# Expert stage of a transformer block: up and gate products with the weights held still in TensorE

## The chip, the cores and the metric

The kernel runs on one core of one Trainium2 chip. A core has TensorE (matrix products, results to PSUM), VectorE, ScalarE and GpSimd (which share the on-chip memory SBUF), SyncE (here it only issues transfers) and 16 DMA engines. The metric is the device time of one execution in microseconds (us); less is better.

## What is computed

Input x has 16 sequences of 256 tokens with 256 features, fp32: 4096 tokens in all. After a layer norm two branches run on the normalised rows: windowed attention with 16 heads of 128 (rotary positions, a window of 64), and a mixture of 16 experts, two per token, with one shared expert. The output is x + attention * silu(mixture).

```python
xn = _layernorm(x, axis=-1)
s = _L0_attn_ref(xn, L0_attn_w_qkv, L0_attn_w_o)
...
logits = flat @ router_w.T
_, topk_idx = jax.lax.top_k(logits + router_bias, TOPK)
...
for e in range(N_EXPERTS):
    h = jax.nn.silu(flat @ Wu[e]) * (flat @ Wg[e])
    out = out + combine[:, e:e + 1] * (h @ Wd[e])
...
g = _silu(_L0_ffn_ref(xn, ...))
x = x + s * g
```

The part that matters here is the loop over the experts: for each token and each of its two experts, two products of 256 by 128 (up and gate), silu(up) * gate, and one product of 128 by 256 (down).

## The kernel before

The program has four stages. Stage A normalises the rows, transposes them and computes the router's logits. Stage B, beside the shared expert, chooses two experts for each token and builds a table: the 8192 token and expert pairs are sorted by expert and padded, so that they fill 80 *slots* of 128 rows (`ST` = 80), each of one expert. `slot_i` holds the token numbers of each slot and `eid_i` the expert of each slot. Stage C, the expert stage, works through the slots. Stage D is attention, eight turns of 32 units; it also combines the branches.

Each engine runs its own program, in order; engines wait for each other by semaphores. The order in stage C is written out by hand, as `slot_step` on each engine: step t does a piece of several slots, so that they overlap. `runs(t, lag)` says whether the piece with that lag is done in step t; `UG` = 2, `HT` = 3 and `DN` = 5 are the lags of the up and gate products, of the transpose of the hidden tile, and of the down product.

- GpSimd gathers the 128 token rows of a slot (256 fp32 features each, one row per partition) from memory with an indirect transfer into one of eight buffers `xs` (line 462). It does so eight slots ahead, as soon as TensorE has transposed the slot that had the buffer (`c_tx`), and every fourth time it copies four columns of `slot_i` first (line 459).
- TensorE in step t: up and gate products of slot t-2 (line 1234), the token transposes of slot t (line 1225), the down product of slot t-5 (line 1245), the transpose of the hidden tile of slot t-3 (line 1249). Its loop over the slots is unrolled, and it reads the expert of each slot from `eid_i` into a register (line 1214).
- ScalarE: Silu of the up half (line 636), copy of the transposed tokens to `xsT` (line 639), copy of the result to `yc` (line 643). SyncE stores `yc` (line 384).
- VectorE: the product of Silu and gate into `hc` (line 943), and the copy of its transpose into `hcT` (line 947).
- Every fourth step ScalarE and VectorE also split a piece of 512 columns of the attention weights into a high and a low part (lines 656 and 964), and after step 7 the two halves of the first token group (lines 646 and 952), for stage D.

All expert weights lie in SBUF, in `we`: for each expert and each half c of the 256 features 128 up columns and 128 gate columns, then the down weights. In the up and gate products the transposed tokens are the operand that is held still in TensorE, and the 256 weight columns move through, at an address from the register. The result has the tokens on the partitions. The down product needs the hidden tile with the features on the partitions, which is what line 1249 and its copy are for. An fp32 product is two passes in the profile, each with a weight load of its own; a transpose is one.

Of the kernel before, what the change touches and what calls it, by code (L numbers as in the profile page):

```python
# [26 lines left out]
ALU = mybir.AluOpType  # L27
ACT = mybir.ActivationFunctionType
AX = mybir.AxisListType.X

P = 128
D = 256
DC = D // P
# [9 lines left out]
E = 16  # L43
F = 128
# [6 lines left out]
UG, HT, DN = 2, 3, 5  # L51
YR = CU // 2
ST = SLOT_TILES
# [4 lines left out]
WE_LOADS = 6  # L58
WD = E * DC * 2 * F
# [49 lines left out]
def wait(eng, sem, value):  # L109

    if not isinstance(value, int) or value > 0:
        eng.wait_ge(sem, value)


def wait_apart(eng, sem, value, carrier):


    eng.wait_ge(sem, value)
    if not isinstance(value, int):
        eng.sem_inc(carrier, 1)  # L120


def build(nc, x, consts_keep, consts_route, small, we, wqkv, wv, wo, out):
# [6 lines left out]
    m = {}  # L130
    s = {}
    with ctx:
        def sb(scope, name, shape, dt=F32):
            t = scope.enter_context(nc.sbuf_tensor(name, shape, dt))
            m[name] = t
            return t
# [94 lines left out]
        with ExitStack() as c:  # L231
            m["slot_cur"] = [sb(c, f"slot_cur{i}", [P, CU // 2], I32) for i in range(2)]
            m["xs"] = [sb(c, f"xs{i}", [P, D]) for i in range(CU)]
            m["xsT"] = [sb(c, f"xsT{i}", [P, DC, P]) for i in range(2)]
            m["silc"] = [sb(c, f"silc{i}", [P, F]) for i in range(2)]
            m["hc"] = [sb(c, f"hc{i}", [P, F]) for i in range(2)]
            m["hcT"] = [sb(c, f"hcT{i}", [P, P]) for i in range(2)]
            sb(c, "place_of_p", [P, 1792])
            m["yc"] = [sb(c, f"yc{i}", [P, D]) for i in range(YR)]
        with ExitStack() as d:  # L240
            m["rot"] = [sb(d, f"rot{i}", [P, GT]) for i in range(2)]
# [10 lines left out]
        bank = [ctx.enter_context(nc.psum_tensor(f"bank{i}", [P, 512], F32)) for i in range(8)]  # L252

        for n in (
            "pool_carrier dve_carrier sp_carrier act_carrier "

            "keep_in route_in small_in small_hi small_lo we_in qkv_in x_in0 x_in1 x_in2 x_in3 a_stat a_aggr a_rstd a_norm0 a_norm1 "
            "a_xT a_raw a_rt a_rtev a_lg xn_out0 xn_out1 xn_out2 xn_out3 xT_out0 xT_out1 "

            "sx_in0 sx_in1 a_xhi a_xlo a_ug a_sil a_h a_hhi a_hlo a_y a_yev ys_out0 ys_out1 "  # L260

            "b_const b_chain b_eq b_oi b_sub b_exp b_both b_cnt b_cntb b_cum b_eid b_row b_oh b_mm b_tab b_end "

            "c_cur c_x0 c_x1 c_x2 c_x3 c_x4 c_x5 c_x6 c_x7 c_tx c_xT c_ug c_sil c_h c_ht c_hT c_y c_yev y_out0 y_out1 y_out2 y_out3 "

            "w_in0 w_in1 w_in2 w_in3 w_hi w_lo xx_in xx_hi xx_lo d_init d_proj d_qs d_cos d_sin d_rope d_v d_ve d_s d_max d_exp d_rc d_pn d_t d_te "
            "d_pv d_ahi d_alo d_o d_ofree d_cur d_g sh_in d_y d_tanh d_gate xr_in d_out out_st").split():
            s[n] = ctx.enter_context(nc.semaphore(n))
# [10 lines left out]
        def runs(t, lag):  # L279

            return not isinstance(t, int) or lag <= t < ST + lag

        def y_stored(n, r):


            return n * (CU // YR) + (r - DN) // YR + ((r - DN) % YR == YR - 1)
# [233 lines left out]
        def _(act):  # L520
# [111 lines left out]
            def slot_step(t, r, n):  # L632
                q = r % 2
                if runs(t, UG):
                    act.wait_ge(s["c_ug"], t - UG + 1)
                    nc.scalar.activation(m["silc"][q][:, :], bank[2 + q][:, 0:F], ACT.Silu).then_inc(s["c_sil"], 1)
                if runs(t, 0):
                    act.wait_ge(s["c_tx"], t + 1)
                    nc.scalar.copy(m["xsT"][q][:, :, :].rearrange("p c n -> p (c n)"), bank[q][:, 0:D]).then_inc(s["c_xT"], 1)
                if runs(t, DN):  # L640
                    wait(act, y_out[(r - DN) % YR], 16 * y_stored(n, r))
                    act.wait_ge(s["c_y"], t - DN + 1)
                    nc.scalar.copy(m["yc"][(r - DN) % YR][:, :], bank[6 + (r - DN) % 2][:, 0:D]).then_inc(s["c_yev"], 1)
# [4 lines left out]
            for t in range(CU):  # L648
                slot_step(t, t, 0)

            def slot_turn(n):
                for r in range(CU):
                    slot_step(n * CU + r, r, n)
                    if r % YR == 1:
                        i = r // YR
                        nc.scalar.copy(qkv_part(n * 2 + i - 2)[0], m["qkv_raw"][:, bass.ds((n * 2 + i - 2) * 512, 512)]).then_inc(s["w_hi"], 1)
# [79 lines left out]
        def _(dve):  # L736
            tt, ts, stt = nc.vector.tensor_tensor, nc.vector.tensor_scalar, nc.vector.scalar_tensor_tensor
# [129 lines left out]
            c, n, k = m["endsA"], m["endsB"], 1  # L867
            while k < E:
                step(tt(n[:, pad:pad + E], c[:, pad:pad + E], c[:, pad - k:pad - k + E], ALU.add))
                c, n, k = n, c, k * 2  # L870
# [63 lines left out]
            for k, t in enumerate((m["t1"], m["t2"])):  # L934
                last = tt(m["w12"][:, k, :], t[:, :], m["tsum"][:, :], ALU.mult)
            last.then_inc(s["b_end"], 1)


            def slot_step(t, r):
                q = r % 2  # L940
                if runs(t, UG):
                    dve.wait_ge(s["c_sil"], t - UG + 1)
                    tt(m["hc"][q][:, :], bank[2 + q][:, F:2 * F], m["silc"][q][:, :], ALU.mult).then_inc(s["c_h"], 1)
                if runs(t, HT):
                    q = (r - HT) % 2
                    dve.wait_ge(s["c_ht"], t - HT + 1)
                    nc.vector.tensor_copy(m["hcT"][q][:, :], bank[4 + q][:, 0:P]).then_inc(s["c_hT"], 1)

            def group_lo(g, c):
                dve.wait_ge(s["xx_hi"], DC * g + c + 1)  # L950
# [3 lines left out]
            for t in range(CU):  # L954
                slot_step(t, t)
# [49 lines left out]
            for t in range(ST, ST + HT):  # L1005
                slot_step(t, t - ST)
# [4 lines left out]
            for par in range(2):  # L1011
                last = nc.vector.memset(m["p"][par][:, 128:192], 0.0)
# [68 lines left out]
        def _(pe):  # L1081
            mm = nc.tensor.matmul
# [129 lines left out]
            def experts(t, n):  # L1212

                _, values = nc.values_load_multi_w_load_instructions(
                    m["eid_i"][0:1, bass.ds(t, n)], engines=[mybir.EngineType.PE], min_val=0, max_val=E - 1,
                    skip_runtime_bounds_check_because="stage B bounds the table's values by E - 1, and none is below 0")
                return values


            def slot_transposed(t, r, n):  # L1220
                if runs(t, UG):
                    pe.wait_ge(s["c_xT"], t - UG + 1)
                pe.wait_ge(c_x[r], 16 * (n + 1))
                for c in range(DC):
                    last = nc.tensor.transpose(bank[r % 2][:, c * P:(c + 1) * P], m["xs"][r][:, c * P:(c + 1) * P], m["ident"])  # L1225
                last.then_inc(s["c_tx"], 1)

            def slot_step(t, r, n, e, transposed=False):

                q = r % 2  # L1230
                if runs(t, UG):
                    pe.wait_ge(s["c_xT"], t - UG + 1)
                    for c in range(DC):
                        last = mm(bank[2 + q][:, 0:2 * F], m["xsT"][q][:, c, :],  # L1234
                                  m["we"][:, bass.ds(e[t - UG] * (DC * 2 * F) + c * 2 * F, 2 * F)], start=c == 0, stop=c == DC - 1)
                    last.then_inc(s["c_ug"], 1)
                    if t - UG + 1 < ST:
                        e.extend(experts(t - UG + 1, 1))
                if runs(t, 0) and not transposed:
                    slot_transposed(t, r, n)  # L1240
                if runs(t, DN):
                    q = (r - DN) % 2
                    pe.wait_ge(s["c_hT"], t - DN + 1)
                    wait(pe, s["c_yev"], t - DN - 1)
                    mm(bank[6 + q][:, 0:D], m["hcT"][q][:, :], m["we"][:, bass.ds(e[t - DN] * D + WD, D)], start=True, stop=True).then_inc(s["c_y"], 1)  # L1245
                if runs(t, HT):
                    q = (r - HT) % 2
                    pe.wait_ge(s["c_h"], t - HT + 1)
                    nc.tensor.transpose(bank[4 + q][:, 0:P], m["hc"][q][:, :], m["ident"]).then_inc(s["c_ht"], 1)  # L1249

            e = list(experts(0, 1))
            for t in range(ST):
                slot_step(t, t % CU, t // CU, e)
# [39 lines left out]
            def first_values(j):  # L1293
                wait(pe, s["d_ve"], j)
                for c in range(DC):
                    last = values(m["xb"][0], 0, j, c, c == 0, c == DC - 1)
                last.then_inc(s["d_v"], 1)
# [13 lines left out]
            scores(0, 0, 0)  # L1311
            first_values(2)
            first_values(3)
            for n in ("c_hT", "c_yev"):
                pe.wait_ge(s[n], ST)
            pe.wait_ge(s["w_lo"], QKV_PIECES + 1)

# [107 lines left out]
```

## Time and profile before

| | us |
|---|---|
| three timed runs | 1360.48, 1364.56, 1365.01 |
| their median | 1364.56 |
| the profiled execution | 1361.61 |
| its span, first to last instruction | 1359.8 |
| TensorE busy in it | 1323.9 |
| start of the first up product and of the last one (line 1234) | 130.1, 259.1 |

The profile is of one execution. It gives the busy time of each engine, the idle time before groups of instructions with what ended it, the chain of work that ended last, and a timeline. PE is TensorE's products, PEld its weight loads, DVE VectorE, ACT ScalarE, POOL GpSimd, SP SyncE; a q behind the name is the engine's sequencer. L1234 is line 1234 of the kernel. The ends of TensorE's products are modelled, so the pace is read from their starts.

### The profile page before, as it was taken

The page shows a single profiled execution, that of the slowest core. Times are in us where ns is not written, and L with a number is a line of the kernel's source. Part 1 is how long each engine was busy: PE and PEld are TensorE (multiplying, and loading weights), DVE is VectorE, ACT ScalarE, POOL GpSimd, SP SyncE. Part 2 cuts the span into 40 slices and gives each one's busy share as a digit, 9 for nine tenths or more (in the row PEclk, how much of TensorE's full clock was granted, in tenths as well). Part 3 has the DMA queues.
Part 4 walks back from the last instruction along what each step waited for, and adds up shares of the span by engine and source line. Part 5 has one row for each costly group of instructions (what it writes and reads, how often), then busy time and mean ns, then how long its engine had stood idle before and what let it go on. Part 6 is the DMA issues. An engine that isn't in the chain of part 4 may idle for free.

```text
span 1359.8 us, 25379 instructions
## 1 busy us (share of the span) xinstructions
PE 1323.9 (97%) x7967; PEld 1161.6 (85%) x7967; DVE 928.8 (68%) x2847; ACT 978.2 (72%) x2601; POOL 851.7 (63%) x719
## 2 busy tenths in 40 slices
PE   5998999999999999999999999999999999999997
PEld 2677888888989898989898989898989898989996
DVE  7884444466777677767776777677767776777676
ACT  4656666787777777777777777777777777777775
POOL 0356666357666866686668666866686668667763
PEclk9999999999999999999999999999999999999999
DMA  8666555711001000100010001100100010001000
GB/s 313 258 230 208 167 163 158 175 48 36 13 1 63 25 8 1 63 28 6 2 61 28 5 3 61 29 4 8 56 27 6 11 53 28 5 16 44 20 1 32
DMA packets 50681, 83.81 MB, mean 62 GB/s; under 512 B 5120, under 2 KB 40064, under 8 KB 49792
## 3 DMA queue, kind: packets, MB, share of 16 engines
q1 hardware_dynamic: 43648, 63.40, 13.7%
q0 software_dynamic: 6912, 18.88, 5.7%
q8 instruction: 66, 1.08, 0.3%
q14 instruction: 55, 0.45, 0.1%
HBM read 55.00 MB, written 27.26 MB: 60 GB/s over the span
## 4 chain that ended last, share of the span: by engine, by line
PE 93%; ACT 2%; DVE 2%; DMA 2%; POOL 1%; issue 0%; SPq 0%; POOLq 0%; ACTq 0%; DVEq 0%
PE bank L1087 54%; PE bank L1347 6%; PE bank L1326 6%; PE bank L1273 6%; PE bank L1234 5%; PE bank L1348 4%; PE bank L1272 4%; PE bank L1245 3%; PE bank L1225 1%; PE bank L1105 1%; DMA xg<-in_x 1%; PE bank L1249 1%; DMA xs<-xn_rows,slot_cur 0%; PE bank L1098 0%; PE bank L1193 0%
## 5 line engine op out<-in xcount | busy, mean ns | idle before, releaser
L487 POOL TENSOR_TENSOR rot<-rot,keep 128x512 f32<-128x512 f32 x256 | 331.6, 1295 | 320.7 <-ACT rot L676 320.6
L492 POOL TENSOR_TENSOR qk<-qcos,rot 128x512 f32<-128x512 f32 x256 | 329.0, 1285 | 41.1 <-DVE qcos L985 4.3
L1087 PE MATMUL bank<-xb,wqkv_hi 128*128 128x512 f32 x1024 | 343.2, 416 | 0.0
L1002 DVE TENSOR_SCALAR p<-p,rsum 128x128 f32<-128x128 f32 (+1 forms) x512 | 275.8, 578 | 9.0
L993 DVE CUSTOM_DVE_ANT_0 p<-bank,keep 128x128 f32<-128x128 f32 (+1 forms) x512 | 146.1, 322 | 161.3 <-PE bank L1273 160.3
L1087 PE MATMUL bank<-wo_hi,ao 128*128 128x256 f32 x1024 | 245.0, 302 | 0.9 <-DVE ao L1043 0.9
L675 ACT COPY rot<-bank 64x512 f32<-64x512 f32 x256 | 149.1, 582 | 98.5 <-PE bank L1087 98.0
L685 ACT ACTIVATE p<-p,nmax 128x128 f32<-128x128 f32 (+1 forms) x512 | 216.2, 427 | 0.8 <-DVE nmax L993 0.6
L1087 PE MATMUL bank<-xb,wqkv_lo 128*128 128x512 f32 x512 | 201.3, 393 | 0.0
L716 ACT CAST ao<-bank 128x256 fp32r<-128x256 f32 x256 | 95.3, 372 | 126.3 <-PE bank L1348 121.8
L985 DVE TENSOR_TENSOR qcos<-bank,keep 128x512 f32<-128x512 f32 x256 | 175.6, 686 | 6.6 <-ACT rot L676 6.2
L1087 PEld LDWEIGHTS bank<-wo_hi,ao 128*128 128x128 f32 x1024 | 175.6, 189 | 1.2 <-DVE ao L1043 1.1
L1087 PEld LDWEIGHTS bank<-xb,wqkv_hi 128*128 128x128 f32 x1024 | 157.4, 191 | 0.6
L712 ACT COPY pT<-bank 128x384 f32<-128x384 f32 x256 | 123.0, 481 | 43.6 <-PE bank L1326 42.6
L1087 PE MATMUL bank<-wv_hi,xb 128*128 128x512 f32 x384 | 151.7, 395 | 0.0
L676 ACT COPY rot<-bank 64x512 f32<-64x512 f32 x256 | 147.7, 577 | 3.0
L1087 PE MATMUL bank<-wo_lo,ao 128*128 128x256 f32 x512 | 144.0, 281 | 0.0
L999 DVE RECIPROCAL rsum<-psum 128x2 f32<-128x2 f32 x256 | 42.5, 166 | 139.4 <-ACT p L685 139.4
L1347 PE MATMUL bank<-pT,v 128*128 128x192 f32 x512 | 127.5, 331 | 1.7 <-ACT pT L712 1.7
L1326 PE MATMUL bank<-keep,p 128*128 128x128 f32 x768 | 125.9, 273 | 0.9 <-DVE p L1002 0.9
L1273 PE MATMUL bank<-qk 128*128 128x192 f32 x512 | 125.7, 327 | 0.0
L1347 PEld LDWEIGHTS bank<-pT,v 128*128 128x128 f32 x512 | 93.9, 188 | 31.5 <-issue 12.0
(164 smaller groups left out, 2535.7 us busy)
## 6 DMA issues: line engine op xcount, KB each, us to landing
slot_rows<-yc SPq DMA_DIRECT2D x80, 128.0 KB, 2.0
we<-in_we SPq DMA_DIRECT2D x6, 1024.0 KB, 6.7
qkv_raw<-in_wqkv SPq DMA_DIRECT2D x9, 512.0 KB, 5.9
xg<-in_x SPq DMA_DIRECT2D x8, 512.0 KB, 9.2
xn_rows<-xn SPq DMA_DIRECT2D x8, 512.0 KB, 5.0
xT_groups<-xT_raw SPq DMA_DIRECT2D x8, 512.0 KB, 3.9
shared_rows<-ysh SPq DMA_DIRECT2D x8, 512.0 KB, 4.8
xb_raw<-xT_groups SPq DMA_DIRECT2D x8, 512.0 KB
```

Of the source, the lines that this page charges most:

```text
L487: nc.gpsimd.tensor_tensor(rot, rot, sin, ALU.mult).then_inc(s["d_sin"], 1)
L492: nc.gpsimd.tensor_tensor(m["qk"][head_par][par][:, :], m["qcos"][par][:, :], m["rot"][par][:, :], ALU.add).then_inc(s["d_rope"], 1)
L675: nc.scalar.copy(m["rot"][b][0:64, :], bank[b][64:128, :])
L676: nc.scalar.copy(m["rot"][b][64:128, :], bank[b][0:64, :]).then_inc(s["d_qs"], 1)
L685: last = nc.scalar.activation(m["p"][par][:, cols], m["p"][par][:, cols], ACT.Exp, bias=m["nmax"][par][:, k:k + 1], scale=-1.0, accum_out= ...
L985: tt(m["qcos"][par][:, :].rearrange("p (b n) -> p b n", b=2), bank[par][:, :].rearrange("p (b n) -> p b n", b=2), cos, ALU.mult).then_inc( ...
L993: last = nc.vector.tensor_tensor_reduce(out=m["p"][par][:, to], in0=bank[2][:, cols], in1=mask[:, cols], scale=-SCALE, scalar=3e38, op0=AL ...
L1002: last = ts(m["p"][par][:, cols], m["p"][par][:, cols], m["rsum"][par][:, k:k + 1], None, ALU.mult)
L1087: last = mm(dst, w[a], v[b], start=start and i == 0, stop=stop and i == 2, skip_group_check=shared_bank)
L1273: mm(bank[2][:, 128:320], q[:, at + 128:at + 256], k[:, at + 64:at + 256], start=True, stop=True).then_inc(s["d_s"], 1)
L1326: last = nc.tensor.transpose(bank[3][:, k * P:(k + 1) * P], m["p"][u % 2][:, k * P:(k + 1) * P], m["ident"])
L1347: mm(bank[4][:, 0:192], v[:, 2 * b, col:col + HD], m["pT"][u % 2][:, 0:192], start=True, stop=False, skip_group_check=True)
```

## The change

In the up and gate products the operands change places: the weights are held still and the transposed tokens move. Each product of 256 columns becomes two of 128, up and gate apart, and the result has the features on the partitions, with the 128 tokens in each of two column ranges of the same bank. VectorE's product of Silu and gate then writes directly what the down product takes (`hcT`, now four buffers); the transpose of the hidden tile, its copy and the semaphores `c_ht` and `c_hT` go.

The held operand doesn't take its address from the register here. VectorE reads the expert of slot t into a register of its own in step t and copies that expert's 512 columns from `we` to one of two places `wug` (`up_weights`); TensorE waits for the copy (`c_w`), and VectorE waits, ahead of the copy, until the up products of slot t-2 have read the place (`c_ug`). TensorE now also waits, ahead of the up products, until VectorE has read the bank two slots ago (`c_h`).

```diff
--- before.py
+++ after.py
@@ -233,9 +233,9 @@
             m["xs"] = [sb(c, f"xs{i}", [P, D]) for i in range(CU)]
             m["xsT"] = [sb(c, f"xsT{i}", [P, DC, P]) for i in range(2)]
             m["silc"] = [sb(c, f"silc{i}", [P, F]) for i in range(2)]
-            m["hc"] = [sb(c, f"hc{i}", [P, F]) for i in range(2)]
-            m["hcT"] = [sb(c, f"hcT{i}", [P, P]) for i in range(2)]
-            sb(c, "place_of_p", [P, 1792])
+            m["wug"] = [sb(c, f"wug{i}", [P, DC * 2 * F]) for i in range(2)]
+            m["hcT"] = [sb(c, f"hcT{i}", [P, P]) for i in range(4)]
+            sb(c, "place_of_p", [P, 768])
             m["yc"] = [sb(c, f"yc{i}", [P, D]) for i in range(YR)]
         with ExitStack() as d:
             m["rot"] = [sb(d, f"rot{i}", [P, GT]) for i in range(2)]
@@ -261,7 +261,7 @@
-            "... c_ug c_sil c_h c_ht c_hT c_y c_yev ..."
+            "... c_ug c_sil c_h c_w c_y c_yev ..."
@@ -633,7 +633,7 @@
                 q = r % 2
                 if runs(t, UG):
                     act.wait_ge(s["c_ug"], t - UG + 1)
-                    nc.scalar.activation(m["silc"][q][:, :], bank[2 + q][:, 0:F], ACT.Silu).then_inc(s["c_sil"], 1)
+                    nc.scalar.activation(m["silc"][q][:, :], bank[2 + q][:, 0:P], ACT.Silu).then_inc(s["c_sil"], 1)
                 if runs(t, 0):
                     act.wait_ge(s["c_tx"], t + 1)
                     nc.scalar.copy(m["xsT"][q][:, :, :].rearrange("p c n -> p (c n)"), bank[q][:, 0:D]).then_inc(s["c_xT"], 1)
@@ -936,15 +936,25 @@
             last.then_inc(s["b_end"], 1)
 
 
+            def up_weights(t, r):
+
+                _, (e,) = nc.values_load_multi_w_load_instructions(
+                    m["eid_i"][0:1, bass.ds(t, 1)], engines=[mybir.EngineType.DVE], min_val=0, max_val=E - 1,
+                    skip_runtime_bounds_check_because="stage B bounds the table's values by E - 1, and none is below 0")
+                nc.vector.tensor_copy(m["wug"][r % 2][:, :], m["we"][:, bass.ds(e * (DC * 2 * F), DC * 2 * F)]).then_inc(s["c_w"], 1)
+
             def slot_step(t, r):
                 q = r % 2
                 if runs(t, UG):
                     dve.wait_ge(s["c_sil"], t - UG + 1)
-                    tt(m["hc"][q][:, :], bank[2 + q][:, F:2 * F], m["silc"][q][:, :], ALU.mult).then_inc(s["c_h"], 1)
-                if runs(t, HT):
-                    q = (r - HT) % 2
-                    dve.wait_ge(s["c_ht"], t - HT + 1)
-                    nc.vector.tensor_copy(m["hcT"][q][:, :], bank[4 + q][:, 0:P]).then_inc(s["c_hT"], 1)
+                    tt(m["hcT"][(r - UG) % 4][:, :], bank[2 + q][:, P:2 * P], m["silc"][q][:, :], ALU.mult).then_inc(s["c_h"], 1)
+                if isinstance(t, int) and t >= ST:
+                    return
+                if runs(t, UG):
+                    wait_apart(dve, s["c_ug"], t - UG + 1, s["dve_carrier"])
+                up_weights(t, r)
+
+            dve.wait_ge(s["we_in"], 16 * WE_LOADS)
 
             def group_lo(g, c):
                 dve.wait_ge(s["xx_hi"], DC * g + c + 1)
@@ -1230,9 +1240,12 @@
                 q = r % 2
                 if runs(t, UG):
                     pe.wait_ge(s["c_xT"], t - UG + 1)
-                    for c in range(DC):
-                        last = mm(bank[2 + q][:, 0:2 * F], m["xsT"][q][:, c, :],
-                                  m["we"][:, bass.ds(e[t - UG] * (DC * 2 * F) + c * 2 * F, 2 * F)], start=c == 0, stop=c == DC - 1)
+                    wait(pe, s["c_h"], t - UG - 1)
+                    pe.wait_ge(s["c_w"], t - UG + 1)
+                    for k in range(2):
+                        for c in range(DC):
+                            last = mm(bank[2 + q][:, k * P:(k + 1) * P], m["wug"][q][:, (2 * c + k) * F:(2 * c + k + 1) * F],
+                                      m["xsT"][q][:, c, :], start=c == 0, stop=c == DC - 1)
                     last.then_inc(s["c_ug"], 1)
                     if t - UG + 1 < ST:
                         e.extend(experts(t - UG + 1, 1))
@@ -1240,14 +1253,9 @@
                     slot_transposed(t, r, n)
                 if runs(t, DN):
                     q = (r - DN) % 2
-                    pe.wait_ge(s["c_hT"], t - DN + 1)
+                    pe.wait_ge(s["c_h"], t - DN + 1)
                     wait(pe, s["c_yev"], t - DN - 1)
-                    mm(bank[6 + q][:, 0:D], m["hcT"][q][:, :], m["we"][:, bass.ds(e[t - DN] * D + WD, D)], start=True, stop=True).then_inc(s["c_y"], 1)
-                if runs(t, HT):
-                    q = (r - HT) % 2
-                    pe.wait_ge(s["c_h"], t - HT + 1)
-                    nc.tensor.transpose(bank[4 + q][:, 0:P], m["hc"][q][:, :], m["ident"]).then_inc(s["c_ht"], 1)
-
+                    mm(bank[6 + q][:, 0:D], m["hcT"][(r - DN) % 4][:, :], m["we"][:, bass.ds(e[t - DN] * D + WD, D)], start=True, stop=True).then_inc(s["c_y"], 1)
             e = list(experts(0, 1))
             for t in range(ST):
                 slot_step(t, t % CU, t // CU, e)
@@ -1311,7 +1319,7 @@
             scores(0, 0, 0)
             first_values(2)
             first_values(3)
-            for n in ("c_hT", "c_yev"):
+            for n in ("c_h", "c_yev"):
                 pe.wait_ge(s[n], ST)
             pe.wait_ge(s["w_lo"], QKV_PIECES + 1)
```

## Rows read from the trace of the kernel before

**Rows 1.** Page, part 1: busy us of each engine, share, instructions:
```profile
PE 1323.9 (97%) x7967; PEld 1161.6 (85%) x7967; DVE 928.8 (68%) x2847; ACT 978.2 (72%) x2601; POOL 851.7 (63%) x719
```

**Rows 2.** Page, part 4: last chain by line, shares of the span:
```profile
PE bank L1087 54%; PE bank L1347 6%; PE bank L1326 6%; PE bank L1273 6%; PE bank L1234 5%; PE bank L1348 4%; PE bank L1272 4%; PE bank L1245 3%; PE bank L1225 1%; PE bank L1105 1%; DMA xg<-in_x 1%; PE bank L1249 1%; DMA xs<-xn_rows,slot_cur 0%; PE bank L1098 0%; PE bank L1193 0%
```

**Rows 3.** Windows view: length, busy (count) PE, PEld, DVE, ACT, POOL; clock, DMA:
```profile
130.00:257.00 127.00, 127.00 (x698) 107.39 (x697) 55.09 (x174) 85.41 (x252) 74.09 (x92) 0.99 0.61 160
```

**Rows 4.** Timeline of a slot: start us, length us, engine, line, tiles:
```profile
206.54 1.03 PE L1234 MATMUL bank<-we,xsT 128*128 x4
...
207.41 0.38 PE L1225 MATMUL bank<-keep,xs 128*128 128x128 f32 x2
...
207.61 0.28 ACT L636 ACTIVATE silc<-bank 128x128 f32<-128x128 f32 x1 [0.60 <-PE bank L1234]
...
207.63 0.60 PE L1245 MATMUL bank<-we,hcT 128*128 x2
...
207.92 0.29 DVE L943 TENSOR_TENSOR hc<-bank,silc 128x128 f32<-128x128 f32 x1 [0.88 <-ACT silc L636]
...
208.06 0.27 PE L1249 MATMUL bank<-keep,hc 128*128 128x128 f32 x1
...
208.17 1.03 PE L1234 MATMUL bank<-we,xsT 128*128 x4
...
208.37 0.29 DVE L947 COPY hcT<-bank 128x128 f32<-128x128 f32 x1 [0.16 <-PE bank L1249]
...
208.76 0.95 POOL L462 DMA_INDIRECT xs<-xn_rows,slot_cur  x1 [0.30 <-issue]
...
209.33 0.69 DVE L964 TENSOR_TENSOR wqkv_lo<-qkv_raw,wqkv_hi  x1 [0.67 <-ACT wqkv_hi L656]
```

**Rows 5.** Timeline of TensorE in the attention stage:
```profile
601.79 0.38 PE L1272 MATMUL bank<-qk 128*128 128x128 f32 x2
602.01 0.49 PE L1273 MATMUL bank<-qk 128*128 128x192 f32 x2
602.34 0.49 PE L1326 MATMUL bank<-keep,p 128*128 128x128 f32 x3
602.59 0.36 PE L1087 MATMUL bank<-wo_hi,ao 128*128 128x256 f32 x1
```

**Rows 6.** Groups of VectorE by shape: busy us, mean ns, idle:
```profile
L879 DVE CAST pos_i<-pos 128x64 int32<-128x64 f32 x1 | 0.2, 195 | 0.0
...
L793 DVE CAST tri_b<-route 128x128 bf16<-128x128 f32 x1 | 0.2, 222 | 0.0
```

**Rows 7.** Sequencer of lines 1214 and 964: ns min/median/max, starts:
```profile
L1214 PEldq TENSOR_LOAD <-eid_i x80: 295/302/1278, 123.9 to 256.1; - x80
...
L964 DVEq FUSED_REGOPS  x18: 87/90/110, 144.1 to 254.8; - x18
```

**Rows 8.** Timelines of VectorE and GpSimd in stage B:
```profile
74.30 0.20 DVE L881 TENSOR_SCALAR tmp_i<-pos_i 128x64 int32<-128x64 int32 x1
...
74.75 1.22 DVE L881 TENSOR_SCALAR tmp_i<-pos_i 128x64 int32<-128x64 int32 x1
...
74.63 1.30 POOL L438 TENSOR_TENSOR hs<-hs,sil 128x512 f32<-128x512 f32 x1 [1.86 <-ACT hs L578]
```

**Rows 9.** Timeline at the start of the expert stage:
```profile
140.83 1.29 DVE L952 TENSOR_TENSOR xb<-xb_raw,xb 128x512 fp32r<-128x512 f32 x2 [0.52 <-ACT xb L646]
...
141.47 1.47 POOL L462 DMA_INDIRECT xs<-xn_rows,slot_cur  x1 [0.30 <-issue]
```

**Rows 10.** Timeline of gathers, last token transposes, gathers' time to landing:
```profile
157.27 0.97 POOL L462 DMA_INDIRECT xs<-xn_rows,slot_cur  x1 [1.00 <-POOL slot_cur L459]
...
163.14 0.97 POOL L462 DMA_INDIRECT xs<-xn_rows,slot_cur  x1 [0.97 <-PE bank L1225]
...
256.23 0.38 PE L1225 MATMUL bank<-keep,xs 128*128 128x128 f32 x2
...
DMA to landing us min/median/max: 2.8/3.3/6.8
```

More of the change, by code:

```diff
@@ L262, in build @@
             "b_const b_chain b_eq b_oi b_sub b_exp b_both b_cnt b_cntb b_cum b_eid b_row b_oh b_mm b_tab b_end "
-            "c_cur c_x0 c_x1 c_x2 c_x3 c_x4 c_x5 c_x6 c_x7 c_tx c_xT c_ug c_sil c_h c_ht c_hT c_y c_yev y_out0 y_out1 y_out2 y_out3 "
+            "c_cur c_x0 c_x1 c_x2 c_x3 c_x4 c_x5 c_x6 c_x7 c_tx c_xT c_ug c_sil c_h c_w c_y c_yev y_out0 y_out1 y_out2 y_out3 "
             "w_in0 w_in1 w_in2 w_in3 w_hi w_lo xx_in xx_hi xx_lo d_init d_proj d_qs d_cos d_sin d_rope d_v d_ve d_s d_max d_exp d_rc d_pn d_t d_te "
```

## The prediction

> **What bounds the kernel now.** I read the busy table first: TensorE works for 97% of the span [rows 1]. The chain that ended last lies mostly in the attention products of line 1087, which the change doesn't touch; the expert stage appears in it through TensorE too: the up and gate products (line 1234), the down product (1245), the token transposes (1225) and the transpose of the hidden tile (1249) [rows 2]. In the stage's steady part TensorE is busy for the whole 127 us, at a granted clock of 0.99 [rows 3], and in the list of waits of that stretch TensorE does not stand at all; the others wait for it. So a slot costs what TensorE needs for it, and the other engines matter only once they are later than TensorE.
>
> One slot is read from the timeline [rows 4], by the starts of the groups, since the ends of pipelined products are modelled. Up and gate: 206.54 to 207.41, 0.87 us, four passes of 256 columns. Two token transposes: to 207.63, 0.22. Down product: to 208.06, 0.43. Hidden transpose: to 208.17, 0.11. Sum 1.63, which is also the distance from 206.54 to 208.17. There are 80 slots: 130 us of the span.
>
> **The change part by part.**
>
> *The hidden transpose goes.* 0.11 us of TensorE per slot, in a stretch without idle time, so on the path: 80 x 0.11 = 8.8 us. With it go its wait and VectorE's copy of the result, 0.29 at 208.37 [rows 4], neither on the path.
>
> *The products are cut differently.* Four passes over 256 columns become eight over 128, so eight weight loads instead of four. The nearest row is the same type at the same width in the attention stage: two passes of 128 columns take 601.79 to 602.01, 0.11 each [rows 5]. Eight take 0.88, so 0.01 more than now. The bound above: from 601.79 to 602.59 stand seven passes of 128 and 192 columns, each with a weight load of its own, 0.114 on average [rows 5]; that makes 0.91, or 0.04 more. Nothing below 0.87 is in sight, as the columns streamed are the same number. I take 0.01, the row of the same shape. A slot on TensorE then takes 1.63 - 0.11 + 0.01 = 1.53 us, a gain of 0.10 (bounds 0.07 and 0.11).
>
> *The copy of the weights.* VectorE copies 128x512 fp32 from one place in SBUF to another per slot. No row has this. Single-input operations within SBUF took 195 ns at 64 columns and 222 at 128 [rows 6]; the slope of 0.43 ns a column gives 0.39 us at 512. The other end is a two-input operation of 512 columns, 0.69 [rows 4]. I take 0.39, since those two rows are single-input and SBUF to SBUF as this is.
>
> *The address.* VectorE now reads the expert's number into a register, as TensorE's sequencer does in 302 ns, and computes an address, 90 ns on VectorE [rows 7]. With one more address, for the table's entry, and the two waits I estimate 0.75 us from the multiply's start to the copy's start; the lower end is 0.29 (all of it beside the multiply), the upper 1.04 (all of it behind it).
>
> *The new wait.* TensorE's up product of slot t waits for the copy of slot t; behind it on its queue stand the next expert load, the token transposes and the down product, so all of TensorE stops if it is late. The copy goes into the place that the up product of slot t-2 read. So a ring is closed over two slots, and I add it up from the start of an up product: 1.07 to the Silu (206.54 to 207.61), 0.31 to the multiply (207.92) [rows 4], 0.75 to the copy, 0.39 for the copy, 0.15 for the release and TensorE's issue (an estimate: the copy at 208.37 starts 0.04 after the modelled end of its transpose [rows 4], the rest is for TensorE's issue). Sum 2.67. The up product that needs it starts two slots later, at 2 x 1.53 = 3.06. The copy is hidden with 0.39 us to spare. VectorE's other new wait, for the up products of slot t-2, is over before it is reached, because the Silu before it waited for the same products. The wait for the hidden tile that frees the accumulator looks two slots back and is long over.
>
> Every fourth slot VectorE also splits a piece of the attention weights, 0.69 us from 209.33 [rows 4]. It ends 3.48 after the start of the up product at 206.54; the next multiply follows it (to 3.77) while the register load runs beside the split, the copy ends at 4.16, and with the 0.15 it is ready at 4.31 for a use at 3 x 1.53 = 4.59: 0.28 to spare. VectorE's work per slot goes from 0.29 + 0.29 + 0.17 (a quarter of the split) to 0.29 + 0.39 + 0.17, of 1.53. GpSimd's gathers, when not held by TensorE, come four in 163.14 - 157.27 = 5.87 us, 1.47 a slot [rows 10]; 1.53 still leaves it 0.06. The gathers run up to eight slots ahead.
>
> *The ends of the stage.* The first two copies come while TensorE still waits for the first tokens. The last three hidden transposes, 0.3 us, stand where the attention's first products already wait for ScalarE to clear the banks; I count them as no gain.
>
> **Sum:** 80 x 0.10 - 0.3 = 7.7 us. The profiled execution took 1361.61 us, so it would take 1353.9. The three timed runs had 1360.48, 1364.56 and 1365.01; the mean of all four is 1362.9, and I take it as the base: **1355.2 us**. With the bounds (5.6 to 8.8) and a base between 1360.5 and 1365.0 this case alone reaches from 1351.7 to 1359.4. The runs differ by 0.3% among themselves, so a change of under 0.3%, 4.1 us, can't be told from none.
>
> **Rivals.**
>
> *A. The copies and GpSimd's gathers hold each other up (slower).* VectorE and GpSimd do exclude each other in this trace: a single-input operation on 64 columns that takes 0.20 us took 1.22 when it began inside a GpSimd tensor operation, and ended 0.04 us after it [rows 8]. The copy is of that kind, and GpSimd spends 0.95 of each 1.47 us in a gather. For the rival: a gather that began while VectorE was in a two-input operation took 1.47 us instead of 0.95 and ended 0.82 after VectorE's, so its start was held [rows 9]. Against it: the two-input operation at 209.33 began within a gather that ran from 208.76 to 209.70, and took its 0.69 [rows 4]. So the hold is at the gather's beginning. Whether a single-input copy, which may use the ports for writing as well, is as harmless in the middle of a gather, no row shows.
> The Trainium skill speaks against this change here: its page "SBUF — State Buffer", section "SBUF: two separate sides", says that while VectorE runs an operation that takes both ports, which it says an fp32 copy within SBUF does, GpSimd is locked out and can't write the descriptors of its transfers. The held start agrees with it; for a copy in the middle of a gather no row here does or doesn't.
> Two places where it would show. (A1) The gathers get longer by d. The gather at 157.27 is the 25th; 55 follow, 16 looped ones stand ahead of it. The last lands at 157.27 + 16d + 55 x (1.47 + d) + 3.3 = 241.4 + 71d, and today's last token transpose is at 256.3 [rows 10]. From d = 0.21 the stage is slower than before. If only the starts are hit, and at random, some 0.3 us of each 1.5 us hold a start, by 0.15 on average: d is 0.2 x 0.15 = 0.03 and costs nothing. At d = 0.30 (most of a copy each time) it is 262.7, 6.4 us late: 1369. (A2) The copy waits w for the gather's end. The ring gives a slot of (2.67 + w)/2: it costs from w = 0.39 and is slower than before from w = 0.59. At w = 0.8 it is 1.73, 0.10 x 72 = 7 us: 1370.
>
> *B. VectorE's chain becomes the bound, and the gain is used up (no change).* If the register load begins only after the multiply, and the copy goes at the two-input speed, the ring is 1.07 + 0.31 + 1.04 + 0.69 + 0.15 = 3.26, a slot 1.63: exactly today's, 1363. One of the two alone leaves 2.96 or 2.97, still under 3.06, though with a margin of 0.1 that every fourth slot's split would eat: some 1 to 3 us lost, 1357 to 1359. For it: the load on VectorE is in no row. Against it: TensorE's own load of 302 ns runs beside products without an idle gap.
>
> **How the numbers follow.** The forecast 0.50, A1 0.18, A2 0.12, B 0.20. The forecast with B's milder form is faster by over 0.3%, B's full form is within it, A ends slower: faster 0.50, within 0.20, slower 0.30. The range runs from 1351.5 (below the forecast's own end, so some 0.05 lie under it) to 1370, which leaves about half of A out, 0.15.
>
> **What would show it.** In the profile after: line 1249's group gone, eight up passes in 0.88 us, up products 1.53 us apart, TensorE's busy share of the stage still 100% and no TensorE wait on the copy; the copy at about 0.39 us; gathers still at 0.95. A1 shows as longer gathers and TensorE waiting for a landing; A2 as copies of up to 1.3 us; B as VectorE's gap between multiply and copy above 0.75 and TensorE waiting for the copy. The forecast is wrong if the up products stand more than 1.58 us apart.

## The result and the profile after

The changed kernel takes 1356.76 us (median of seven runs, 1356.33 to 1358.46), the kernel before 1360.85 in the same series (1360.48 to 1365.01). The ratio is 0.9965, 95% interval 0.9955 to 0.9975: 3.4 to 6.1 us faster. The forecast was 1355.2; the gain in it was 7.7. The profiled execution after took 1356.33 us, its span is 1354.4 against 1359.8 before, 5.4 less. Of these 5.3 lie between the first and the last up product and 0.4 in an earlier start of the stage (129.7 against 130.1); behind the last up product 0.3 are lost.

The busy table of the page, changed kernel, answers to [rows 1]: TensorE still works for 97% of the span.

```profile
PE 1317.9 (97%) x8207; PEld 1168.2 (86%) x8207; DVE 944.6 (70%) x2848; ACT 977.8 (72%) x2601; POOL 856.8 (63%) x719
```

Windows of the expert stage, changed kernel; the columns are those of [rows 3], so the second number is TensorE's busy time:

```profile
150.00:200.00 50.00, 50.00 (x390) 47.58 (x389) 29.35 (x73) 35.10 (x106) 34.80 (x42) 1.00 0.60 170
200.00:240.00 40.00, 40.00 (x313) 38.54 (x313) 23.12 (x60) 27.90 (x85) 27.32 (x33) 1.00 0.63 165
240.00:252.00 12.00, 11.68 (x90) 10.82 (x89) 6.53 (x19) 7.71 (x24) 2.50 (x3) 1.00 0.87 147
```

In the steady part the second number equals the first: TensorE has no idle time that this view shows, as before, so a slot is still the sum of its passes. In the last 12 us 0.32 are missing; that is new.

Timeline of TensorE over two slots, changed kernel, to be held against [rows 4]:

```profile
204.24 1.05 PE L1247 MATMUL bank<-xsT,wug 128*128 128x128 f32 x8
205.13 0.38 PE L1235 MATMUL bank<-keep,xs 128*128 128x128 f32 x2
205.35 0.60 PE L1258 MATMUL bank<-we,hcT 128*128 x2
205.78 1.05 PE L1247 MATMUL bank<-xsT,wug 128*128 128x128 f32 x8
```

The transpose of the hidden tile is gone; the eight up and gate passes (now line 1247) take 204.24 to 205.13, 0.89, and up products stand 1.54 apart. Over dozens of slots the distance is 1.5434 us, before it was 1.6275: 0.084 per slot instead of the 0.10 of the forecast.

Waits of 140 to 252, changed kernel (engine, tile and line, what it waited for: us in total, times, longest), the lines that matter:

```profile
DVE wug L944 <- issue: 29.3, 54, 0.8
...
POOL xs L462 <- PE bank L1235: 20.9, 31, 1.0
...
ACT yc L643 <- DMA slot_rows<-yc: 2.0, 3, 1.1
PEld bank L1247 <- ACT xsT L639: 0.7, 1, 0.7
...
PE bank L1247 <- DVE wug L944: 0.3, 1, 0.3
```

In this list GpSimd still waits for TensorE, not TensorE for its gathers, and TensorE waits for VectorE's copy (wug) once. The starts of the up products show more places where a slot is longer than 1.543, most of them by too little to stand in the list: +0.02, +0.08 and +0.13 between 140.6 and 145.4, +0.05 at 161, +0.10 at 186, +0.22 and +0.53 from 247.5 on; 1.13 us together. (The last distance, behind the longest of them, is 1.40 where profiles without a stall at the end have 1.33; these 0.07 are not in the sum.) The first two, on VectorE and TensorE:

```profile
140.16 1.29 DVE L962 TENSOR_TENSOR xb<-xb_raw,xb 128x512 fp32r<-128x512 f32 x2 [0.24 <-ACT xb L646]
141.37 0.28 DVE L950 TENSOR_TENSOR hcT<-bank,silc 128x128 f32<-128x128 f32 x1
141.57 0.43 DVE L944 COPY wug<-we 128x512 f32 x1
...
142.14 1.13 PE L1247 MATMUL bank<-xsT,wug 128*128 128x128 f32 x8
...
143.76 1.05 PE L1247 MATMUL bank<-xsT,wug 128*128 128x128 f32 x8
```

Two splits of 0.69 in a row (line 962) stand ahead of the multiply and the copy; the copy ends at 142.00, the products that need it begin at 142.14, 0.02 late, and take 1.13 instead of 1.05. The kernel before had the same splits at 140.83 [rows 9], but no product waited behind them.

The next three, +0.13, +0.05 and +0.10, have another cause. TensorE's load of the expert's number (line 1224) and VectorE's (line 941), the same kernel, at 143 to 145, in ns (min/median/max); then TensorE's over 140 to 252:

```profile
L1224 PEldq TENSOR_LOAD <-eid_i x1: 756/756/756, 143.6 to 143.6; - x1
...
L941 DVEq TENSOR_LOAD <-eid_i x1: 529/529/529, 143.8 to 143.8; - x1
...
L1224 PEldq TENSOR_LOAD <-eid_i x72: 296/306/756, 140.1 to 251.3; - x72
```

The two loads run at the same time and both are long. The address of the down product's weights stands behind TensorE's load in its queue (the number in it was loaded four steps earlier, so only the order counts), and the weight load of that product, at 144.90, comes 0.13 late. TensorE's three longest loads of the stage's loop, 756, 742 and 723 ns, lie at 143.6, 185.6 and 160.8: exactly at these three places. Before, the longest in this stretch took 327.

At the stage's end, same kernel, on ScalarE, VectorE and TensorE:

```profile
247.45 1.05 PE L1247 MATMUL bank<-xsT,wug 128*128 128x128 f32 x8
...
248.45 0.41 PE L1235 MATMUL bank<-keep,xs 128*128 128x128 f32 x2
...
248.68 0.37 ACT L643 COPY yc<-bank 128x256 f32<-128x256 f32 x1 [1.09 <-DMA slot_rows<-yc]
248.95 0.62 ACT L656 CAST wqkv_hi<-qkv_raw  x1
...
249.22 1.05 PE L1247 MATMUL bank<-xsT,wug 128*128 128x128 f32 x8
...
249.75 0.69 DVE L974 TENSOR_TENSOR wqkv_lo<-qkv_raw,wqkv_hi  x1 [1.37 <-ACT wqkv_hi L656]
250.36 0.28 DVE L950 TENSOR_TENSOR hcT<-bank,silc 128x128 f32<-128x128 f32 x1
250.72 0.43 DVE L944 COPY wug<-we 128x512 f32 x1
...
251.29 1.13 PE L1247 MATMUL bank<-xsT,wug 128*128 128x128 f32 x8 [0.32 <-DVE wug L944]
```

The two long distances here have different causes. The first, +0.22 behind 247.45, has nothing to do with the copy: the token transposes begin at 248.45, 1.00 after the up products instead of 0.89. The gather that they need was issued at 240.65, took GpSimd its usual 0.95, and landed only at 248.31:

```profile
DMA to landing us min/median/max: 7.7/7.7/7.7
```

So here TensorE did wait for a gather, 0.11 us, and the passes behind it lost another 0.11.

The second, +0.53 behind 249.22, is a chain to read link by link: ScalarE's copy to an output tile waits 1.09 for a store that has not landed; so ScalarE's cast of the attention weights comes late; VectorE's split waits 1.37 for the cast; multiply and copy stand behind the split; TensorE waits for the copy. A late store reached TensorE here only through the new wait.

What copies and gathers do to each other, from VectorE's and GpSimd's rows of the same kernel:

```profile
166.41 0.43 DVE L944 COPY wug<-we 128x512 f32 x1 [0.71 <-issue]
166.60 1.05 POOL L462 DMA_INDIRECT xs<-xn_rows,slot_cur  x1 [0.30 <-issue]
...
207.18 0.29 DVE L950 TENSOR_TENSOR hcT<-bank,silc 128x128 f32<-128x128 f32 x1 [0.30 <-ACT silc L636]
207.35 0.97 POOL L462 DMA_INDIRECT xs<-xn_rows,slot_cur  x1 [1.00 <-PE bank L1235]
207.97 0.59 DVE L944 COPY wug<-we 128x512 f32 x1 [0.49 <-issue]
...
219.84 0.97 POOL L462 DMA_INDIRECT xs<-xn_rows,slot_cur  x1 [0.99 <-PE bank L1235]
220.24 0.43 DVE L944 COPY wug<-we 128x512 f32 x1 [0.41 <-issue]
```

Three cases. A gather that begins while a copy runs ends 0.81 after the copy does (166.84 to 167.65), so its start is held, by 0.10 here. A copy that begins 0.62 into a gather takes 0.59 instead of 0.43 and ends 1.21 after the gather's start. A copy that begins 0.40 into a gather runs its 0.43, and the gather takes the 0.97 that gathers behind a wait take without a copy too (at most 0.968 in the run without copies, below). On average, 150 to 240, a gather takes 1.020 us against 0.952 before, and a copy 0.460.

### The profile page after: what moved, and what is told of

Same layout as the page of the kernel before. It is cut to its first block, busy times and chain, and to the rows that moved or that the text cites. A ratio compares the mean times of both kernels' runs of the same rounds, so it can differ in the third digit from the quotient of the medians.

```text
span 1354.4 us, 26021 instructions
## 1 busy us (share of the span) xinstructions
PE 1317.9 (97%) x8207; PEld 1168.2 (86%) x8207; DVE 944.6 (70%) x2848; ACT 977.8 (72%) x2601; POOL 856.8 (63%) x719
## 4 chain that ended last, share of the span: by engine, by line
PE 92%; ACT 2%; DMA 2%; DVE 2%; POOL 1%; issue 0%; SPq 0%; POOLq 0%; DVEq 0%; ACTq 0%
PE bank L1097 55%; PE bank L1355 6%; PE bank L1334 6%; PE bank L1281 6%; PE bank L1247 5%; PE bank L1280 4%; PE bank L1356 4%; PE bank L1258 2%; PE bank L1235 1%; PE bank L1115 1%; DMA xg<-in_x 1%; DMA slot_rows<-yc 0%; DMA xs<-xn_rows,slot_cur 0%; PE bank L1108 0%; PE bank L1203 0%
```

## The experiments

The slot's length is read in each from the starts of the up products. A time is that of one execution, if nothing else is said; on the same chip the kernel before took 1362.04 (one execution, for the first four runs) or 1361.11 (median of nine, for the last four).

**The transpose kept, with the new cut.** Changed kernel plus

```diff
+                if runs(t, HT):
+                    pe.wait_ge(s["c_h"], t - HT + 1)
+                    nc.tensor.transpose(bank[4 + (r - HT) % 2][:, 0:P], m["hcT"][(r - HT) % 4][:, :], m["ident"])
```

> The changed kernel with one transpose more in each slot: TensorE transposes the hidden tile into a bank that nothing reads, at the place where the transpose stood before. Theory (a slot is the sum of TensorE's passes): up products stand 1.543 + 0.109 = 1.652 us apart in the middle of the stage, 80 slots x 0.109 = 8.7 us more in all. That is 0.025 more than before's 1.6275, which is what cutting four products of 256 columns into eight of 128 costs (0.89 against 0.865). Rival (the slot is set by GpSimd's gathers or by VectorE's copy, which TensorE only follows): the added pass falls into waiting time, up products stay at 1.543 to 1.58 apart and the kernel gets under 4 us longer.

Timeline of TensorE in this kernel:

```profile
205.69 1.06 PE L1247 MATMUL bank<-xsT,wug 128*128 128x128 f32 x8
...
207.23 0.27 PE L1261 MATMUL bank<-keep,hcT 128*128 128x128 f32 x1
207.34 1.06 PE L1247 MATMUL bank<-xsT,wug 128*128 128x128 f32 x8
```

1364.42 us, span 1362.6; 1.655 us per slot throughout, without a single stall, not even where the changed kernel has its 1.13. The transpose is worth 0.112 per slot, and what is left over the kernel before, 1.655 - 1.6275 = 0.0275, is the price of eight passes for four. So the forecast's second term, 0.01, was too small.

**The copy left out.** Changed kernel without VectorE's register load, its copy and its wait ahead of them, and

```diff
-                    pe.wait_ge(s["c_w"], t - UG + 1)
-                            last = mm(bank[2 + q][:, k * P:(k + 1) * P], m["wug"][q][:, (2 * c + k) * F:(2 * c + k + 1) * F],
+                            last = mm(bank[2 + q][:, k * P:(k + 1) * P], m["we"][:, (2 * c + k) * F:(2 * c + k + 1) * F],
```

> The changed kernel without VectorE's copy, its register load and TensorE's wait for them: TensorE holds still the up and gate weights of expert 0, read straight from their place at a fixed address, in every slot (the choice of the expert is left out for up and gate). Theory (copy hidden, passes set the slot): up products stay 1.543 apart in the middle, each of the eight passes still takes 0.112, gathers that met a copy fall from 1.06 to 1.19 back to 0.95, the stalls of 0.23 us in all at the slots with two splits early in the stage go, and the kernel is 0.2 to 1.3 us faster. Rival (the copy, through the gathers, sets the pace): the slot falls under 1.53 and the kernel is over 1.5 us faster. A second rival, that the passes are slow since their weights were just written: each falls to 0.109, the slot to 1.52, 1.8 us in all.

The gathers (ns: min/median/max) in this kernel, then in the changed kernel, 150 to 240:

```profile
L462 POOL DMA_INDIRECT xs<-xn_rows,slot_cur x58: 942/946/968, 151.2 to 238.9; - x58
```

```profile
L462 POOL DMA_INDIRECT xs<-xn_rows,slot_cur x59: 942/968/1187, 149.4 to 239.4; - x59
```

1355.04 us, span 1353.2, and the slot is 1.5434 as with the copy. So copy and held gathers cost the steady slot nothing; the seven stalls are gone (the one behind the late gather too, which landed in time here), and the last up product begins 1.34 us earlier. ScalarE's copy still waits up to 0.7 us for a store here, and no stall follows. TensorE's own load, with no other beside it, has 427 ns as its longest. Each pass still takes 0.112, so that the weights are freshly written isn't the reason for the 0.112.

**A second copy added.** Changed kernel plus

```diff
+                nc.vector.tensor_copy(m["place_of_p"][:, r % 2 * 384:r % 2 * 384 + 384], m["we"][:, 0:384])
```

> The changed kernel with a second copy of 128 x 384 ahead of the expert's in each slot, into a place that nobody reads, some 0.33 us by the rate of the copy of 128 x 512 (0.43). Theory (about 0.3 us of the ring over two slots is spare: 2 x 1.543 = 3.09 against 1.09 + 0.31 + 0.78 + 0.43 + 0.15 = 2.76): the ring becomes 3.09, so plain slots stay at 1.54 to 1.58, and slots with a split or with a copy that meets a gather go beyond; the kernel is 1 to 5 us longer. Rival 1 (nothing of the ring is spare): each slot grows by half of 0.33, to 1.71, 13 us. Rival 2 (the gathers decide): each of them is held by a second copy, GpSimd's step goes from 1.47 to 1.8 or so, and slots with it, 20 us or more.

Timeline of VectorE in this kernel:

```profile
205.83 0.29 DVE L951 TENSOR_TENSOR hcT<-bank,silc 128x128 f32<-128x128 f32 x1
206.44 0.36 DVE L944 COPY place_of_p<-we 128x384 f32<-128x384 f32 x1 [0.32 <-issue]
206.72 0.42 DVE L945 COPY wug<-we 128x512 f32 x1
```

1358.08 us, span 1356.3, 1.9 longer than the changed kernel. Up products are 1.543 apart in some slots, 1.57 to 1.62 in the others, 1.565 on average from 153 to 240. The second copy takes 0.36 of its own, and the expert's copy starts 1.04 after the multiply on average, in the slots without a split, instead of 0.85. Read slot by slot from 150 to 240, in those slots, the ring (from an up product's start to the end of the copy behind its multiply, and 0.15) comes to 2.81 to 3.16 against the 3.09 of two slots, so it is over full in some; in the changed kernel it is 2.68 to 3.05. Gathers take 0.992 on average, less than in the changed kernel, so the loss is the ring's and not GpSimd's.

**The register load first.** Changed kernel with VectorE's load of the expert's number moved ahead of its wait:

```diff
+                if not isinstance(t, int) or t < ST:
+                    e = expert_of(t)
                 if runs(t, UG):
                     dve.wait_ge(s["c_sil"], t - UG + 1)
...
-                up_weights(t, r)
+                up_weights(e, r)
```

> The changed kernel with VectorE's load of the expert's number moved ahead of its wait for the silu, so that the copy follows the multiply directly. Theory (the load is 0.44 to 0.66 of the 0.78 us between multiply and copy, and lies in the ring, but the ring has 0.3 spare): the copy starts 0.3 to 0.4 after the multiply; the slot stays 1.543, the stalls of 0.23 us at the slots with two splits go, the kernel is 0 to 0.5 us faster. Rival (the copy now begins within the gathers more often, and holds them): gathers lengthen, GpSimd's step passes 1.54 and the slot with it, 1.56 to 1.62, 1.5 to 6 us longer.

One execution took 1357.23, span 1355.4, slot 1.543. Five more were then timed.

> The changed kernel with the load of the expert's number ahead of VectorE's wait, timed. In one look its slot was 1.543 as in the changed kernel, fewer gathers met a copy, and its last up product began 0.4 us earlier. Theory (the copy is hidden either way): a ratio to before of 0.996 to 0.997, as the changed kernel's 0.9965. Rival (fewer held gathers and stalls count): below 0.9955.

VectorE in this kernel, and the gathers, 150 to 240:

```profile
207.23 0.29 DVE L955 TENSOR_TENSOR hcT<-bank,silc 128x128 f32<-128x128 f32 x1 [0.43 <-ACT silc L636]
207.45 0.43 DVE L947 COPY wug<-we 128x512 f32 x1
```

```profile
L462 POOL DMA_INDIRECT xs<-xn_rows,slot_cur x59: 945/949/970, 149.2 to 239.5; - x59
```

The copy starts 0.22 after the multiply instead of 0.78 (207.18 to 207.97 above), so the load was 0.56 of that gap. With it the copies fell clear of most gathers, whose median is back at 0.949. And the slot stays 1.543. Timed: 1355.83 us median of five, ratio 0.996, interval 0.9946 to 0.9973, not to be told from the changed kernel's 0.9965. Of the early stalls those at the two splits stay, +0.05 and +0.08, against my expectation: the multiply ahead of the copy stands behind the splits too. The three at the colliding loads are gone from the timed profile, where TensorE's longest load is 515.

**The kernel before without the transpose.** VectorE's multiply writes the tile that the down product holds, and the lines of the transpose and of its copy go:

```diff
-                    tt(m["hc"][q][:, :], bank[2 + q][:, F:2 * F], m["silc"][q][:, :], ALU.mult).then_inc(s["c_h"], 1)
+                    tt(m["hcT"][(r - UG) % 4][:, :], bank[2 + q][:, F:2 * F], m["silc"][q][:, :], ALU.mult).then_inc(s["c_h"], 1)
...
-                    nc.tensor.transpose(bank[4 + q][:, 0:P], m["hc"][q][:, :], m["ident"]).then_inc(s["c_ht"], 1)
```

> The kernel before without TensorE's transpose of the hidden tile and VectorE's copy of it; the product with the weights of 256 columns stays, and the down product holds the hidden tile as the multiply left it (the hidden tile's transposition is left out). Theory: up products stand 1.6275 - 0.109 to 0.112 = 1.516 to 1.519 us apart, under the changed kernel's 1.543, and the kernel is 8.7 to 9.0 us faster than before. The difference to 1.543 is what eight passes of 128 columns cost over four of 256, 0.025 to 0.028. GpSimd's step of 1.47 is still under it. Rival (GpSimd's gathers already set the changed kernel's slot): up products stay at 1.54.

Timeline of TensorE in this kernel:

```profile
202.47 1.03 PE L1230 MATMUL bank<-we,xsT 128*128 x4
203.33 0.38 PE L1220 MATMUL bank<-keep,xs 128*128 128x128 f32 x2
203.55 0.60 PE L1241 MATMUL bank<-we,hcT 128*128 x2
203.98 1.03 PE L1230 MATMUL bank<-we,xsT 128*128 x4
```

1353.88 us, span 1352.1, slot 1.516: 0.112 less than before, and 0.0275 less than the changed kernel. The two differences agree with those of the first experiment, reached from the other side. GpSimd followed at 1.516 with gathers of 0.946, so its step was no floor at 1.54.

**The products in another order.** Changed kernel with the loops exchanged:

```diff
-                    for k in range(2):
-                        for c in range(DC):
+                    for c in range(DC):
+                        for k in range(2):
```

> The changed kernel with its two loops of products exchanged: for each chunk of the tokens first the up weights, then the gate weights, instead of all of up and then all of gate. Theory 1 (a pass of 128 columns that follows another one takes 0.112, whatever it holds, and 0.109 after a longer one): the passes keep 0.109 once and 0.112 seven times, slot 1.543. Theory 2 (0.112 comes from passes that add to the same place as the one ahead of them): some of the passes fall to 0.109, slot 1.53 to 1.537, 0.5 to 1 us.

Timeline of TensorE in this kernel:

```profile
202.30 1.05 PE L1247 MATMUL bank<-xsT,wug 128*128 128x128 f32 x8
203.19 0.38 PE L1235 MATMUL bank<-keep,xs 128*128 128x128 f32 x2
```

1355.52 us, 0.89 for the eight passes, slot 1.543: theory 1. The order leaves the 0.112 where it is. In this order two sums are open at once in one bank, and the result comes out changed; only the time is read. The Trainium skill, page "PSUM — Partial Sum Buffer", section "The four PSUM rules", has a rule for that: of two groups open in one bank the second one's first matmul makes the first group's next one overwrite instead of add. No run here shows that this is what happened.

**Other rows gathered.** Changed kernel with

```diff
-                nc.gpsimd.tensor_copy(m["slot_cur"][h][:, :], m["slot_i"][:, bass.ds(t, half)]).then_inc(s["c_cur"], 1)
+                nc.gpsimd.iota(m["slot_cur"][h][:, :], pattern=[[P, half]], base=0, channel_multiplier=1).then_inc(s["c_cur"], 1)
```

> The changed kernel with gathers that fetch rows 0 to 511 in order, 128 different ones for each slot, in place of the tokens of the table (the choice of tokens is left out). The entries of the table that no token fills point at row 0, and the unfilled ones of the last slots come to whole gathers of one row. Theory (those gathers land late, 7 to 8 us after their issue instead of 3, the stores of the outputs behind them too, 4.5 and 6.6 instead of 2.5, and the copy to the output tile then waits for its store): the gathers of the last ten slots land after 3 to 4 us, the last stores too, and the two long intervals of 1.77 and 2.07 at the end of the stage become 1.54: 0.75 us. Rival (the stage's end itself, with other loads that start there, makes them late): landing times stay at 5 to 8 us and the long intervals too.

The gathers' time to landing from 225 us on, in the changed kernel and then in this one:

```profile
DMA to landing us min/median/max: 3.7/4.7/8.0
```

```profile
DMA to landing us min/median/max: 3.2/3.4/3.6
```

1352.84 us, span 1350.6. In the waits of 240 to 253 ScalarE's copy no longer waits for a store, and from 150 us on all up products but the last stand 1.543 or 1.544 apart. From the first up product to the last it is 121.67 us instead of 122.98; the other 2.5 us of the span are an earlier start of the stage. With the late landings both long distances at the end are gone, the one behind a gather and the one behind a store, which fits the late landings as their cause. That it is the repeated row and not the order of the others isn't told apart, as all rows were exchanged. The stall at the end is also not the same in each execution: 0.75 us in the changed kernel's profile, 0.50 and none in the two profiles with the load first, 0.24 with the loops exchanged. So its absence from one profile says little by itself; the landing times, at most 3.6 against 8.0, say more.

## Why the prediction was right or wrong

**What bounds it.** Right: TensorE without idle time, a slot the sum of its passes. Kernels with no copy, one copy, an earlier copy and held gathers all have 1.543.

**The hidden transpose, 0.11.** Right: 0.112, by two experiments.

**The cut, +0.01.** This is the term that was mis-sized: 0.0275. The eight passes take 0.89, not 0.88, and the four took 0.863 to 0.865, not 0.87. The starts show the pattern: the first of the eight is followed after 0.109, each of the others after 0.112, while the products of 256 columns take 0.216. Two passes of the attention stage [rows 5] were too few to show it, and both numbers were read to 0.01 where the difference was 0.03. It makes 80 x 0.016 = 1.3 of the 2.3 us that the span's gain fell short. The upper bound, 0.91, held it. The bounds of the whole gain, 5.6 to 8.8, left out the 0.3 of the tail that the sum takes off. With it the lower one is 5.3, which the span's 5.4 just keeps and the 4.1 between the medians does not.

**The copy and the ring.** Copy 0.43 against 0.39, 1.09 to the Silu against 1.07. The gap from multiply to copy, forecast as 0.75, is 0.78 in the slot shown, but 0.85 on average over the 44 slots without a split from 150 to 240, and up to 1.07. With it and the held copies the ring is 2.88 on average against the forecast 2.67, and at most 3.05. Of the 3.09 that leaves 0.21, and 0.04 in the tightest slot, where the forecast had 0.39 to spare: the copy stayed hidden, but more narrowly than forecast. The run with a second copy filled the ring. So B did not come; its load behind the multiply did, but without the slow copy.

**The stalls.** Not in the forecast: 1.13 us in all: 0.10 behind the double splits, 0.28 behind colliding loads, 0.22 behind a gather that landed late, 0.53 behind a late store. The prediction followed every fourth slot's single split through the ring but not the stage's few double splits, which stood in its own rows [rows 9]; it priced VectorE's load but not what it does to TensorE's; and it did not ask which late transfer could reach TensorE, directly or over ScalarE, the split and the copy. That the hidden transposes in the tail are no gain fits: from the last up product to the end it is 1101.7 us against 1101.4. The size, 0.3, can't be read, as this stretch takes 1101.3 to 1103.1 in the other runs.

**A1 and A2.** Both mechanisms are there, and the margins hide them. Gathers are 0.07 longer on average; A1 needed 0.21. Copies are held by 0.24 at most, 0.03 on average; A2 needed 0.39 by the forecast's ring. The gathers that begin under a copy, as the one at 166.60, agree with the rule of the Trainium skill's page "SBUF — State Buffer", section "SBUF: two separate sides", that GpSimd is locked out while VectorE runs such a copy. Another sentence of that section of the Trainium skill, that whoever starts first keeps the shared ports for its whole instruction, does not hold here: the copy at 220.24 ran its full speed within the gather of 219.84, and the measurement decides.

**The number.** 1355.2 against 1356.76. The base, 1362.9, was 2.1 above the later median of 1360.85, the gain of 7.7 above the measured 3.4 to 6.1; the two errors partly cancel, so that the times lie within 1.6 us is in part luck. So is part of the span's 5.4: the earlier start of the stage gives 0.4 of it, and over the runs here that start lies anywhere from 127.2 to 130.8. The ratio's interval reaches to both sides of 0.997, so that the kernel is faster is measured, that it is faster by over 0.3% only its middle.

## What to carry to other kernels

Where an engine has no idle time, a step's worth is its own passes, and the whole question is the price of what replaces them: read it to the nanosecond over many instances, since a difference of 0.016 us eighty times is a quarter of this gain in span. A new wait on a busy engine is hidden as long as its ring has slack, but list all that can stand ahead of it on the engines it runs through, the rare steps and the stage's ends too. Contention that the trace proves is not yet time lost: compare how much of it the margin takes.

## What the runs showed of the hardware

- A gather is sensitive to VectorE's copy at two places: at its start (166.60, held until the copy at 166.41 had ended) and from about 0.5 us on, when it holds a copy that then begins (207.97, 0.59). In between a copy runs its full speed (220.24), but if it is still running late in the gather, the gather gets longer: with a copy that begins 0.52 into it (at 214.13) it takes 1.07. A split with two inputs begun in the middle was not held [rows 4].
- A load of a number into a register by TensorE gets longer when VectorE's begins while it runs. In the changed kernel, 140 to 252, that is so in 30 of 72 cases, which take 305 to 756 ns, 502 on average; the other 42 take at most 316. Where VectorE's load had begun first, as in 20 cases of the run with the load first, TensorE's took at most 310. That is not the only cause: TensorE's 427 and 515 in two of the runs had no load of VectorE beside them, and VectorE's longest, 730 at 184.1, none of TensorE. What lengthens these no run shows. VectorE's loads (ns: min/median/max) in the changed kernel, then with the load first:

```profile
L941 DVEq TENSOR_LOAD <-eid_i x59: 304/458/730, 150.5 to 239.8; - x59
```

```profile
L941 DVEq TENSOR_LOAD <-eid_i x60: 298/318/597, 150.5 to 240.0; - x60
```

- Passes of 128 columns with weights of their own go at 0.112 us when one follows another, whatever the order of the products and whether the weights were just written.
